# A vision tower on eight cores: the last chunk's queries and keys in two parts, its late heads' queries on VectorE, and another order of the front's end

### Which function is being tuned?

```python
h = tokens(x)                                   # patches @ W + b, class token, + positions
def nystrom(x):                                 # padded in front from 37 to 64 tokens, 64 landmarks
    attn = softmax(q @ k.T)                     # per image, 12 heads of 16
    z = attn.T / (max(attn.sum(-1)) * max(attn.sum(-2)))   # both maxima over ALL images and heads
    for _ in range(6):
        xz = attn @ z
        z = 0.25 * z @ (13 * I - xz @ (15 * I - xz @ (7 * I - xz)))
    return proj(attn @ (z @ (attn @ v)))
h = h + nystrom(layernorm(h))
h = h + attention(ln1(h)); h = h + moe_top2_of_8(ln2(h))   # experts 192 -> 768 -> 192, gelu
```

### Which lines change?

The last chunk of seven images becomes two chunks of three and four (Q4, Q5 and K4, K5). The three-image chunk needs no data of the last tile. In both, the three query copies of the late heads leave ScalarE: the product is written to the key bank and one VectorE instruction copies all three. The row maximum is taken in two steps, most of it in step P0, its last reduction at the end, and its diagonal is made by GpSimd. The bias on the own images moves into GpSimd's list as H0. The end of the order lists is rearranged, with four dummy products (two of D2) on TensorE.

```diff
@@ chunks and batches @@
-CHUNKS = [(0, OWN, 0, OT)] + [(OWN + i * CHUNK_IMAGES, CHUNK_IMAGES, OT + i * CHUNK_TILES, CHUNK_TILES)
-                              for i in range(XT // CHUNK_TILES)]
+FIRST_IMAGES = 3
+WHOLE_CHUNKS = XT // CHUNK_TILES - 1
+CHUNK_STARTS = [0] + [OWN + i * CHUNK_IMAGES for i in range(WHOLE_CHUNKS + 1)] + [IMAGES - (CHUNK_IMAGES - FIRST_IMAGES)]
+CHUNKS = []
+for first, end in zip(CHUNK_STARTS, CHUNK_STARTS[1:] + [IMAGES]):
+    others = max(0, end - OWN) * NPATCH
+    CHUNKS.append((first, end - first, OT + -(-others // XR)))
...
+def same_places(chunk):
+
+    return batch_of(CHUNKS[chunk][0] + CHUNKS[chunk][1] - 1 - 2 * CHUNK_IMAGES)
...
+ROW_BATCHES = LAST - 2
+ROW_UNITS = UNIT0[ROW_BATCHES]
...
-KEY_COPIES = 2
-QUERY_COPIES = UNIT_SLOTS + WIDE_HEADS - NG * HU
+EARLY_LAYOUT = [chunk <= WHOLE_CHUNKS for chunk in range(len(CHUNKS))]
+QUERY_COPIES = [UNIT_SLOTS + WIDE_HEADS - NG * HU if early else WIDE_HEADS - HU for early in EARLY_LAYOUT]
+KEY_COPIES = [2 if early else 3 for early in EARLY_LAYOUT]
@@ orders @@
         PE_ORDER = ("E0 E1 E2 T0 W2 T1 E3 T2 Q0 E4 T3 S0 Q1 T4 E5 S1 E6 T5 S2 Q2 T6 M0 M1 E7 S3 E8 T7 S4 "
-                    "Q3 T8 M2 E9 S5 A0 S6 T9 M3 M4 Q4 A1 M5 G0 S7 S8 M6 C2 C3 G1 V0 V1 G2 G3 M7 U0 U1 U2 M8").split()
+                    "Q3 T8 M2 E9 S5 A0 Q4 S6 T9 M3 M4 Q5 S7 A1 M5 G0 S8 M6 C2 G1 V0 C3 V1 M7 G2 D2 G3 U0 D2 M8 U1 U2").split()
 
         DVE_ORDER = ("F0 B0 F1 B1 F2 B2 F3 B3 K0 F4 S0 B4 K1 N0 F5 S1 B5 N1 F6 S2 B6 K2 N2 F7 S3 B7 N3 F8 S4 B8 "
-                     "K3 N4 F9 S5 B9 N5 S6 K4 N6 S7 S8 N7 N8").split()
-
-        ACT_ORDER = ("T0 T1 T2 Q0 T3 X0 Q1 T4 X1 T5 X2 Q2 T6 X3 T7 X4 Q3 T8 X5 A0 T9 X6 Q4 A1 G0 X7 X8 G1 V0 V1 G2 G3 "
+                     "K3 N4 F9 S5 B9 K4 N5 S6 N6 P0 K5 S7 N7 S8 N8").split()
+
+        ACT_ORDER = ("T0 T1 T2 Q0 T3 X0 Q1 T4 X1 T5 X2 Q2 T6 X3 T7 X4 Q3 T8 X5 Q4 A0 T9 X6 Q5 X7 A1 G0 X8 G1 V0 V1 G2 G3 "
                      "U0 U1").split()
 
-        POOL_ORDER = "R2 R3 C0 R4 N0 R5 N1 R6 A0 N2 R7 N3 R8 N4 R9 N5 N6 N7 N8".split()
+        POOL_ORDER = "R2 R3 C0 R4 N0 R5 N1 R6 A0 N2 R7 N3 R8 N4 R9 N5 H0 N6 N7 N8".split()
@@ TensorE: qk, scores, fill @@
-                pe.wait_ge(xt_sb, sum(CHUNKS[chunk][2:]))
+                pe.wait_ge(xt_sb, CHUNKS[chunk][2])
...
+                late_heads(query_bank if EARLY_LAYOUT[chunk] else key_bank)
+                wide_heads(key_bank, D)
...
-                    pe.wait_ge(q_sb, QUERY_COPIES * chunk + (HU, QUERY_COPIES)[g])
-                    pe.wait_ge(k_sb, KEY_COPIES * chunk + g + 1)
+                    pe.wait_ge(q_sb, query_copies(chunk) + HU if g == 0 else query_copies(chunk + 1))
+                    pe.wait_ge(k_sb, key_copies(chunk + 1) - (1 if g == 0 else 0))
...
+            def fill(n):
+
+                pe.wait_ge(v_sb, 1)
+                keep_busy(fill_bank, n)
@@ ScalarE: queries @@
-                for h in range(HU):
-                    copy(qm[LOW, images, HU + h, lo:hi], late_src, qb_mask[h]).then_inc(q_sb, 1)
+                if EARLY_LAYOUT[chunk]:
+                    for h in range(HU):
+                        copy(qm[LOW, images, HU + h, lo:hi], late_src, qb_mask[h]).then_inc(q_sb, 1)
@@ VectorE: keys and the row maximum @@
+                if not EARLY_LAYOUT[chunk]:
+                    _, late_queries = bank_parts(key_bank, LOW, chunk)
+                    masked(qm[LOW, first:first + n, HU:UNIT_SLOTS, lo:hi], late_queries, qb_masks)
                 masked(kt[:, images, 0:HU, lo:hi], src, ka_mask)
...
+            def first_rows(_):
+
+                dve.wait_ge(rz_done, ROW_BATCHES)
+                st.done(VE.tensor_tensor(rowsum[:, 0:ROW_UNITS], zr[:, 0:ROW_UNITS], rz[:, 0:ROW_UNITS], ALU.mult))
+                st.wait()
+                st.done(VE.tensor_reduce(rowtail[:, 0:1], rowsum[:, 0:ROW_UNITS], axis=AX.X, op=ALU.max))
...
-            st.done(VE.tensor_tensor(rowsum[:, :], zr[:, :], rz[:, :], ALU.mult))
+            st.done(VE.tensor_tensor(rowtail[:, 1:], zr[:, ROW_UNITS:], rz[:, ROW_UNITS:], ALU.mult))
             st.wait()
-            st.done(VE.tensor_reduce(red[0:R, 0:1], rowsum[:, :], axis=AX.X, op=ALU.max))
-            st.wait()
-            VE.tensor_scalar(diag[:, 0, :], ident, red[:, 0:1], None, ALU.mult).then_inc(diag_done, 1)
+            VE.tensor_reduce(red[0:R, 0:1], rowtail[:, :], axis=AX.X, op=ALU.max).then_inc(rowmax_done, 1)
@@ GpSimd @@
+            def own_bias(_):
...
+            def first_diagonal():
+
+                pool.wait_ge(rowmax_done, 1)
+                G.tensor_scalar(diag[:, 0, :], ident, red[:, 0:1], None, ALU.mult).then_inc(diag_done, 1)
```

More of the change, by code:

```diff
@@ L125, with batch_of @@
 UNIT_SLOTS = NG * HU
-FIRST_IMAGES = 3
 BATCHES = [(0, OWN, 0)]
-for chunk in range(1, len(CHUNKS)):
+for chunk in range(1, WHOLE_CHUNKS + 1):
     first = CHUNKS[chunk][0]
     BATCHES += [(first, FIRST_IMAGES, chunk), (first + FIRST_IMAGES, CHUNK_IMAGES - FIRST_IMAGES, chunk)]
+BATCHES += [(first, n, chunk) for chunk, (first, n, _) in enumerate(CHUNKS) if chunk > WHOLE_CHUNKS]
 def one_bank(b):
     return BATCHES[b][1] < OWN
-def last_batch(chunk):
-    return max(b for b, batch in enumerate(BATCHES) if batch[2] == chunk)
+def batch_of(img):
+    return max(b for b, batch in enumerate(BATCHES) if batch[0] <= img)
+def same_places(chunk):
+    return batch_of(CHUNKS[chunk][0] + CHUNKS[chunk][1] - 1 - 2 * CHUNK_IMAGES)
 BATCH_UNITS = [n * NU for _, n, _ in BATCHES]
@@ L151, with query_copies, key_copies @@
 SUM_COLS = max(BATCH_UNITS) // SUM_TILES * S
-KEY_COPIES = 2
-QUERY_COPIES = UNIT_SLOTS + WIDE_HEADS - NG * HU
+EARLY_LAYOUT = [chunk <= WHOLE_CHUNKS for chunk in range(len(CHUNKS))]
+QUERY_COPIES = [UNIT_SLOTS + WIDE_HEADS - NG * HU if early else WIDE_HEADS - HU for early in EARLY_LAYOUT]
+KEY_COPIES = [2 if early else 3 for early in EARLY_LAYOUT]
+def query_copies(chunks):
+    return sum(QUERY_COPIES[0:chunks])
+def key_copies(chunks):
+    return sum(KEY_COPIES[0:chunks])
 C_ID = 0
@@ L263, in build @@
         qb_mask = [cst[0:LATE_ROWS, C_QB + h:C_QB + h + 1] for h in range(HU)]
+        qb_masks = cst[0:LATE_ROWS, C_QB:C_QB + HU]
         ka_mask, kb_mask = cst[:, C_KA:C_KA + HU], cst[LATE_ROWS:128, C_KB:C_KB + 2]
@@ L296, in build @@
         rowsum = sb("rowsum", [R, UNITS])
+        rowtail = sb("rowtail", [R, 1 + UNITS - ROW_UNITS])
         an = sb("an", [R, OT, NU, PER, 64])
@@ L326, in build @@
         tok_in, consts_in, late_in, pos_in = sems("tok_in", PIECES), sem("consts_in"), sem("late_in"), sems("pos_in", 3)
-        row_in, btok_ps, btok_sb, half_set, ones_set = (sem("row_in"), sem("btok_ps"), sem("btok_sb"), sem("half_set"),
-                                                        sem("ones_set"))
+        row_in, btok_ps, btok_sb, fixed_set = sem("row_in"), sem("btok_ps"), sem("btok_sb"), sem("fixed_set")
         patches_in = sems("patches_in", OT + XT)
@@ L365, in build @@
         cmb_zero = sem("cmb_zero")
-        x2_one = sem("x2_one")
         an_zero, an_weighted = sem("an_zero"), sem("an_weighted")
+        rowmax_done = sem("rowmax_done")
         bias_masked = sem("bias_masked")
@@ L426, in by_bank, with image_col @@
             return ap.rearrange("p (b u) -> p b u", b=banks)
+        def image_col(img):
+            return img * S if img <= OWN else OWN_COLS + (img - OWN) * NPATCH
         def chunk_cols(chunk):
-            first_tile, n = CHUNKS[chunk][2:]
-            return slice(cols(first_tile).start, cols(first_tile + n - 1).stop)
+            first, n, _ = CHUNKS[chunk]
+            return slice(image_col(first), image_col(first + n))
         def token_range(chunk):
@@ L615, in wide_heads, with late_heads @@
                         last = mm(dst[:, 0:width], wqk1t[k][:, c0:c0 + 128], xt[:, k, cs], start=(k == 0), stop=(k == 1))
-                    return last
+                    last.then_inc(qk_ps, 1)
+                def late_heads(query_dst):
+                    for k in range(2):
+                        for kind, (dst, rows) in enumerate(((query_dst, LOW), (key_bank, HIGH))):
+                            last = mm(dst[rows, width:2 * width], wqk1t[k][:, kind * D + 128:(kind + 1) * D], xt[:, k, cs],
+                                      start=(k == 0), stop=(k == 1))
+                            if k == 1 and kind == 0:
+                                last.then_inc(qk_ps, 1)
                 if chunk >= 1:
-                    pe.wait_ge(q_sb, QUERY_COPIES * chunk)
+                    pe.wait_ge(q_sb, query_copies(chunk))
                 wide_heads(query_bank, 0)
                 if chunk >= 1:
[L624 to L631, removed]
+                    pe.wait_ge(k_sb, key_copies(chunk))
+                late_heads(query_bank if EARLY_LAYOUT[chunk] else key_bank)
+                wide_heads(key_bank, D)
             def scores(b):
@@ L670, in clear_inverse @@
                 if s == 2:
-                    pe.wait_ge(q_sb, QUERY_COPIES * len(CHUNKS))
```

(55 more changed lines are left out.)

### What does the profiler show before the change?

One profiled execution on the slowest core, in us unless ns is written; L12 is line 12 of the kernel. 1 busy time (PEld: TensorE's weight loads), 2 busy tenths in 40 slices (PEclk: granted clock), 3 DMA queues, 4 the chain that ended last, 5 costly groups with the idle time before them and its releaser, 6 DMA issues.

```text
span 169.4 us, 6328 instructions; the slowest of 8 cores (167.0 to 169.4 us)
## 1 busy us (share of the span) xinstructions
PE 160.2 (95%) x2742; PEld 141.5 (84%) x2742; DVE 95.4 (56%) x283; ACT 65.1 (38%) x173; POOL 51.3 (30%) x100
## 2 busy tenths in 40 slices
PE   7996999999999989899999998999989999999982
PEld 5785898879969677699999987978879999999981
DVE  1026467878878688774666636874577244433311
ACT  3001357337264565323333343055446144443320
POOL 8035330475414222533666617201510000000000
PEclk9999999999999999957999999999999999999999
DMA  5899863699940000000000038993000000000000
GB/s 110 184 299 325 284 164 101 192 263 316 339 175 4 0 0 4 6 4 4 0 0 2 0 100 260 316 322 125 0 4 0 4 0 4 2 6 0 4 0 27
DMA packets 7232, 16.72 MB, mean 99 GB/s; under 512 B 1362, under 2 KB 3435, under 8 KB 7212
## 3 DMA queue, kind: packets, MB, share of 16 engines
q1 hardware_dynamic: 7094, 16.38, 31.9%
q10 hardware_dynamic: 118, 0.06, 0.1%
HBM read 16.32 MB, written 0.11 MB: 97 GB/s over the span
## 4 chain that ended last, share of the span: by engine, by line
PE 63%; DVE 19%; POOL 4%; DMA 4%; ACT 3%; issue 3%; SPq 1%; DVEq 0%; POOLq 0%
PE ps L743 15%; PE ps L910 11%; PE ps L894 10%; PE ps L648 5%; PE ps L590 5%; PE ps L615 4%; DMA own_pos_sb<-pos_own 4%; PE ps L627 2%; DVE zs_sb L1149 2%; PE ps L554 2%; DVE kt_sb L1128 2%; ACT qm_sb L938 2%; DVE ex_sb L1142 1%; DVE mx_sb L1140 1%; PE ps L761 1%
## 5 line engine op out<-in xcount | busy, mean ns | idle before, releaser
L1059 ACT ACTIVATE ht_sb<-ps,b1t_sb 128x148 f32<-128x148 f32 x48 | 16.0, 383 | 22.6 <-PE ps L894 19.8
L1333 DVE TENSOR_TENSOR ht_sb<-ht_sb,cb_sb 128x148 f32<-128x148 f32 x48 | 13.4, 312 | 19.7 <-ACT ht_sb L1059 19.3
L894 PE MATMUL ps<-xm_sb,w1t_sb 64*128 64x148 f32 x288 | 21.1, 293 | 0.1
L894 PEld LDWEIGHTS ps<-xm_sb,w1t_sb 64*128 64x128 f32 x288 | 18.8, 187 | 1.6 <-issue 1.2
L910 PE MATMUL ps<-ht_sb,w2t_sb 128*64 128x148 f32 x288 | 19.9, 291 | 0.0
L910 PEld LDWEIGHTS ps<-ht_sb,w2t_sb 128*64 128x64 f32 x288 | 17.9, 137 | 0.9 <-issue 0.9
L1420 POOL TENSOR_TENSOR v_sb<-x_sb,cst_sb 128x228 f32<-128x228 f32 x24 | 14.4, 625 | 13.3 <-PE ps L743 13.3
L1364 POOL TENSOR_TENSOR ex_sb<-ex_sb,rz_sb 114x608 f32<-114x608 f32 (+2 forms) x9 | 9.6, 1069 | 27.3 <-DVE rz_sb L1153 27.3
L590 PE MATMUL ps<-first_in_sb,pt_oth_sb 128*126 128x192 f32 x96 | 17.2, 329 | 0.0
L938 ACT ACTIVATE qm_sb<-ps,cst_sb 64x252 f32<-64x252 f32 (+3 forms) x40 | 15.4, 450 | 1.1 <-PE ps L627 0.9
L590 PEld LDWEIGHTS ps<-first_in_sb,pt_oth_sb 128*126 128x126 f32 x96 | 15.4, 188 | 0.4 <-issue 0.4
(11 more groups left out here) (176 smaller groups left out, 236.8 us busy)
## 6 DMA issues: line engine op xcount, KB each, us to landing
w1t_sb<-w SPq DMA_DIRECT2D x8, 576.0 KB, 11.3
w2t_sb<-w SPq DMA_DIRECT2D x8, 576.0 KB, 6.1
pt_oth_sb<-pat_oth SPq DMA_DIRECT2D x8, 378.0 KB, 8.6
pickt_sb<-pick SPq DMA_DIRECT2D x1, 512.0 KB
first_in_sb<-first SPq DMA_DIRECT2D x1, 402.0 KB, 6.4
wqk_sb<-wqk SPq DMA_DIRECT2D x2, 144.0 KB, 7.1
wv_sb<-wv SPq DMA_DIRECT2D x4, 72.0 KB
wproj_sb<-wproj SPq DMA_DIRECT2D x1, 288.0 KB
```

What stands on the lines that cost most here:

```text
L894: last = mm(h_bank[hidden_bank(j + i)][:, 0:MC], w1t[rows, e, f // 2, c, :], xm[rows, c, :], start=(c == 0), stop=(c == KC - 1))
L1059: nc.scalar.activation(ht[:, j % RING, :], h_bank[hidden_bank(j)][:, 0:MC], ACT.Gelu, bias=b1t[:, e, f:f + 1])\
L1333: VE.tensor_tensor(ht[:, j % RING, :], ht[:, j % RING, :], cb[:, j // FC, :], ALU.mult).then_inc(hc_done, 1)
```

### How long did it take before?

| what | value |
|---|---|
| time, median of 3 (lowest to highest) | 170.88 us (170.82 to 171.64) |
| the profiled execution's own time | 171.19 us |
| its span on the slowest core (core 1) | 169.4 us |
| spans of the eight cores | 167.0 to 169.4 us |
| TensorE busy | 160.2 us, 95% of the span |
| VectorE busy | 95.4 us, 56% |
| ScalarE busy | 65.1 us, 38% |
| GpSimd busy | 51.3 us, 30% |
| chain of waits: TensorE, VectorE, ScalarE | 63%, 19%, 3% |

### What was expected?

The prediction took the front's end to be bound mostly by VectorE, with a serial chain of TensorE products behind it. Its sum: 170.9 + 1.4 (later spread product) - 0.4 (clock) = 171.9 us, range 170.1 to 173.0.

### What happened to the run time?

New time over old: 1.042, so slower.

The changed kernel took 178.12 us (median, 178.06 to 182.10) beside 170.85 us for the kernel before: ratio 1.042, 95% interval 1.039 to 1.045, slower by 7.3 us. The forecast was 171.9 us with a range from 170.1 to 173.0. Ratios leave out disturbed executions (over 1.5% above the fastest of the kernel, or with one half of the chip behind the other), while medians are those of all executions.

A forecast was written before the change was run, and what follows sets the result against it.

The forecast's parts named there:

- the granted clock would pull the other way: TensorE's clock over the whole kernel: the four dummies may keep some cores at full clock, counted as 0.4 us saved.
- the wait of 1.43 us for the last keys: Front's end, VectorE: its 1.43 us wait for the last key product should vanish, as three images go ahead.
- strongest rival: Whole kernel: dummies keep every core at full clock, up to 2.4 us gained, near 169.9 us; faster by over 0.5%: 0.2.
- the late queries: Front's end, VectorE: two new copies of 324 and 432 elements, ahead of the last sums, cost 1.1 us.
- three waits for exponentials: Front's end: VectorE idles through three exponentials of 0.6 to 0.7 us, about 2.1 us, replacing 1.84 us of waits.
- the last reciprocal: End of VectorE's sums in the front: it comes about 2.1 us later.
- the tail behind the last reciprocal: From last reciprocal to spread product: shrinks about 0.7 us; first diagonal leaves VectorE, last column sums precede two value products.
- the spread product: TensorE product starting the serial chain behind the front: moves from 71.01 to near 72.4 us, everything behind it +1.4 us.
- front: Part ahead of the spread product, its end bound mostly by VectorE: the spread product behind it comes 1.4 us later.

### Why was the prediction wrong?

The main cause is TensorE's granted clock. The change makes TensorE idle for 0.95 us ahead of the last batch's scores, at about 61 to 62 us, where the kernel before had 0.61 us. Behind this hole one core or more falls from 2.4 to 1.2 GHz. In the traced execution one core fell at about 63.6 us and kept the low level for 20 us, to about 84 us. It ended 122.6 us after its last normalised tile (VectorE's last scaling in the layer norm, an event ahead of the hole), the others 115.1 to 115.7 us after it, and the slowest core is the time. With five dummy products of TensorE (they add zeros) in the hole and nothing else changed, no core fell and the kernel took 172.35 us in place of 178.12 us. So at least 5.8 us of the 7.3 us are the clock's. One ScalarE copy more in the kernel before, which widened its own hole to 0.85 us, brought it from 170.8 to 177.74 us. The same five dummies put behind the scores, with the hole left open, gave 176.00 us.

Point by point:

- The prediction said that the granted clock would pull the other way: the four dummy products of the new order would keep some cores up, worth 0.4 us. This step failed: the clock took at least 5.8 us. The part on the dips near 71 us was right: seven of eight cores in the trace have none, where five of eight had one, and with TensorE's old list behind the last scores, without the dummies, all eight had one again. But the prediction put TensorE's wait for the last keys at nothing: it never asked what the new order does to TensorE ahead of the last scores, though its own sum had VectorE loaded with more work in front of the very keys that TensorE waits for. The new hole, and a long fall in place of short ones, is what the traces show.
- The prediction said that the wait of 1.43 us for the last keys would vanish. It did on VectorE, and turned round: now TensorE waits 0.95 us for VectorE.
- The prediction's strongest rival counted up to 2.4 us for a full clock, the difference between the spans of cores 0 and 1 in the kernel before. That reading was too large: core 1 reached the last normalised tile 0.9 us later (54.34 against 53.42 us), and from there to the end the two differ by 1.5 us.
- The prediction priced the late queries at 1.1 us for both copies and they took 0.49 and 0.59 us; it put 2.1 us on three waits for exponentials and they are 0.78, 0.65 and 0.78 us. It put the last reciprocal 2.1 us later and it came 1.8 us later. These sizes were right or near.
- The prediction said that the tail behind the last reciprocal would shrink by 0.7 us, partly because the last column sums go ahead of two value products, so that the spread product would come 1.4 us later. This step failed as well. The tail grew by 0.3 us (3.28 to 3.57 us), and the spread product came 2.1 us later. The cause is TensorE's new list, which the prediction never priced: from the last scores on TensorE is busy but for 0.15 us, and the spread product waits for no other engine. With TensorE's list behind the last scores put back as in the kernel before, and the rest of the change kept, the last reciprocal came as late (+1.8 us), the tail shrank by 0.5 us to 2.7 us, the spread product waited 0.43 us for VectorE, and it came 1.25 us later than before, near the forecast. So VectorE's side of the sum was right, and the new list with its four dummies is the other 0.8 us. With the hole filled and VectorE's last two waits closed by its old order of the last four steps, the last reciprocal came 1.0 us sooner and the spread product not at all.
- The sum with full clock: 172.35 us measured with the hole filled, 171.9 us forecast. Without the fall the forecast direction and nearly the size would have stood, but partly by luck, as two errors cancel: a front 0.7 us too short, and dips near 71 us whose removal is worth more than 0.4 us. In the kernel before, two cores reached the last normalised tile at the same time (54.34 and 54.37 us); the one that dipped ended 1.3 us later (169.4 against 168.1 us).

The Trainium skill's page "TensorE: Matmul & The Clock Gate", section "What's actually happening", says that a hardware block sets the array's clock by how busy the array has lately been, and that only two levels occur. This case agrees: every stretch away from an edge is at 1.00 or 0.50. Its section "What you observe" says that the point of the rise to the higher level varies from run to run. Here what differs is which core falls: core 3 in one execution and core 0 in another, and in the traced one all eight have the same hole.

What stays open: why one core falls behind the same hole and its neighbour does not, and how often. With TensorE's old list behind the last scores and the hole kept, no core fell there in the one traced execution, and the kernel took 174.89 us; whether the fall became rarer or only shorter wasn't settled. With VectorE's last keys made ahead of its earlier sums, which closes the hole without dummies and leaves one of 0.56 us behind the scores, the kernel took 172.26 us, but three of ten executions still had a core at 0.951. So the length of this one hole is not the whole rule. A kernel with the hole filled and the tail's dummies taken out wasn't tried.

### What carries over to other kernels?

Before moving work from one engine to another, list where TensorE will wait, and for how long, and compare each wait with the one that was there: an idle stretch under 1 us on the way can cost more than all the work moved, and on eight cores the unluckiest one is the time. Dummy products belong into the hole itself: there they left the front's length as it was (18.73 us), though the rest of the kernel grew by about 0.9 us; behind the hole they made the front 0.94 us longer and only shortened the fall. And when a step of one engine becomes faster, ask which engine sets the end now: here 1.0 us saved on VectorE moved the spread product not at all, as TensorE's list was full.

### What did the runs show of the hardware that I had not expected?

- Every execution of the changed kernel (hole of 0.95 us) and of the kernel before with one more copy (0.85 us) has a core with a mean clock of 0.942 or less, and in the two traces the fall lies at the hole. The kernel before (0.61 us) has no core below 0.973 in any execution.
- The low level can last while TensorE looks busy. The profile shows it busy for all of 64 to 84 us on the core that fell, with small products and dummies at half clock, and the level rose again only when the inverses' dense row of products had begun. With five more dummies right behind the scores it came back after 7 us in the traced execution.
- TensorE waits for its own instructions, "issue" in the profile, some 4 us into the inverses: 0.3 to 0.8 us on the cores of the changed kernel that kept the clock, 0.6 to 1.3 us on those of the kernel with the hole filled (core 5: 0.47 us before, 0.81 us after, 1.29 us filled). The cores with the longest wait also end last behind the last normalised tile: 116.7 us at 1.28 and 1.29 us, 116.0 us at 0.57 us. That is about half of the 0.9 us by which the filled kernel is longer there. It was seen, not tested.
